# A selective-scan mixer: y sums one unit later, a shorter prelude, outputs by halves of the tokens, idle transposes in TensorE's waits, and GpSimd's extra steps spread out

## What was changed

- y sums: up to unit 19, TensorE adds the product of unit u-2 in unit u, and from unit 20 on that of unit u-1 again. From unit 2 on the C row is spread behind the sums instead of ahead of them.
- Prelude: the first chunk of z is no longer projected in it but among the lazy ones. ScalarE copies the high rows of xd, GpSimd takes the rest of the split, and VectorE's part of it is gone; ScalarE loads the table for Exp before it copies xd.
- GpSimd's extra steps for the backward direction: the two additions of a constant go to ScalarE, the others are made in units 8, 10, 12 and 14.
- The halves in which y is summed and gated are halves of the tokens (of all channels) instead of halves of the columns. All products of the forward output are issued inside the loop, and the last products go block by block.
- Transposes whose result nobody reads (`hold_clock`) are added on TensorE: 8 before the spread of the maximum, 33 instead of 24 and 6 instead of 4 around the first norm, 3 and 8 in the prelude, 20 before the loop, 16 and 14 in its first two units.

```diff
--- before.py
+++ after.py
@@ -50,6 +50,8 @@
 SLOTS = EARLY + MIDDLE + LATE
 W1_SLOTS = SLOTS + 1
 
+HOLD_TOP, HOLD_NORM, HOLD_HT = 8, 33, 6
+HOLD_XD, HOLD_DT, HOLD_B, HOLD_UNITS = 3, 8, 20, {0: 16, 1: 14}
 HOLD_FIRST, HOLD_SECOND, HOLD_LAST = {4: 20, 3: 20}, {4: 20, 3: 20}, (20, 6, 4)
 LAST_CHUNKS = 2
 X_COLS = CORES * KC * T
@@ -436,6 +438,8 @@
                 pe.wait_ge(own_used, 1)
                 for k in range(CH):
                     mix(k)
+                pe.wait_ge(acc_used, 2)
+                hold_clock(nc, mem, 5, HOLD_TOP)
                 pe.wait_ge(top, 1)
                 nc.tensor.transpose(bank(mem, 6, 128, 1), mem.one_max, mem.ident).then_inc(spread, 1)
                 pe.wait_ge(top, 2)
@@ -449,7 +453,7 @@
                     mix(k)
 
                 pe.wait_ge(quantised, 1)
-                hold_clock(nc, mem, 7, 24)
+                hold_clock(nc, mem, 7, HOLD_NORM)
 
                 pe.wait_ge(normed, 2)
                 for half in range(2):
@@ -458,17 +462,19 @@
                                                    mem.ident[0:BLK, 0:BLK])
                     last.then_inc(cols_made, 1)
 
-                hold_clock(nc, mem, 7, 4)
+                hold_clock(nc, mem, 7, HOLD_HT)
 
 
 Y_BANK, B_BANK, C_BANK, IN_BANK = (0, 6), 2, 3, 4
-PRELUDE = ([("u", d, c) for d in range(2) for c in range(CH)] + [("z", 0, 0), ("xd", 0, 0)] + [("dt", 0, c) for c in range(CH)])
-
-READERS = {"u": "v", "z": "a", "xd": "v", "dt": "av"}
-
-LAZY = ([("z", 0, 1), ("z", 0, 2), ("xd", 1, 0)] + [("dt", 1, c) for c in range(CH)] + [("z", 1, c) for c in range(CH)])
+PRELUDE = ([("u", d, c) for d in range(2) for c in range(CH)] + [("xd", 0, 0)] + [("dt", 0, c) for c in range(CH)])
+
+READERS = {"u": "v", "xd": "a", "dt": "av"}
+
+LAZY = ([("z", 0, c) for c in range(CH)] + [("xd", 1, 0)] + [("dt", 1, c) for c in range(CH)] + [("z", 1, c) for c in range(CH)])
 LAZY_BANK = 6
-PE_LAZY = {3: (2,), 5: (3, 4), 6: (5,), 12: (6, 7), 13: (8,)}
+PE_LAZY = {1: (2,), 3: (3,), 5: (4, 5), 6: (6,), 12: (7, 8), 13: (9,)}
+LATE_SUMS = 20
+OUTPUT_UNITS = tuple(range(NS + 2, 2 * NS - 1)) + (NS + 8, NS + 10, NS + 12)
 SKIP_UNITS = {8: (0, 0), 10: (0, 1), NS + 4: (1, 0), NS + 6: (1, 1)}
 
 
@@ -485,6 +491,7 @@
                 "b_made c_made c_kept decayed in_made scanned z_made last_z y_added y_whole zeroed gate1 gated out_made "
                 "ve_chain rest").split()))
         UNITS = 2 * NS
+        TH = T // 2
 
         def job(*what):
             return PRELUDE.index(what)
@@ -505,7 +512,11 @@
             return tile.rearrange("p (b t) -> p b t", t=M)
 
         def half(tile, a):
-            return tile[:, a * HALF:(a + 1) * HALF]
+
+            return chunks(tile)[:, :, a * TH:(a + 1) * TH]
+
+        def y_half(d, a):
+            return bank(mem, Y_BANK[d] + a, HALF).rearrange("p (c t) -> p c t", c=CH)
 
         def lazy(*what):
             return LAZY.index(what)
@@ -595,8 +606,8 @@
                     for a in range(2):
                         if u == UNITS - 1:
 
-                            pe.wait_ge(last_z_made, CH - 1 + a)
-                        last = nc.tensor.matmul(bank(mem, Y_BANK[d] + a, HALF), mem.ident, half(mem.flow[u % FLOWS], a), start=n == 0, stop=n == NS - 1)
+                            pe.wait_ge(last_z_made, a + 1)
+                        last = nc.tensor.matmul(y_half(d, a), mem.ident, half(mem.flow[u % FLOWS], a), start=n == 0, stop=n == NS - 1)
                         if n == NS - 1:
                             last.then_inc(y_whole, 1)
                     if n < NS - 1:
@@ -604,8 +615,8 @@
 
                 def add_skip(d, a):
 
-                    pe.wait_ge(skip_ready, d * CH + CH - 1 + a)
-                    nc.tensor.matmul(bank(mem, Y_BANK[d] + a, HALF), mem.ident, half(mem.gated[d], a), start=False, stop=False)
+                    pe.wait_ge(skip_ready, (d + 1) * CH)
+                    nc.tensor.matmul(y_half(d, a), mem.ident, half(mem.gated[d], a), start=False, stop=False)
 
                 def residual(i):
 
@@ -615,12 +626,18 @@
 
                 def out_product(d, c, i):
 
-                    pe.wait_ge(gated, 2 * d + (1 if c == 0 else 2))
+                    pe.wait_ge(gated, 2 * d + i // 2 + 1)
                     step = nc.tensor.matmul(out_psum(i), mem.gated[d][:, c * T + i * BLK:c * T + (i + 1) * BLK],
                                             mem.mix_wT[:, d, c, :], start=False,
                                             stop=d == 1 and c == CH - 1, skip_group_check=True)
                     return step
 
+                def sums_due(u):
+
+                    if u < LATE_SUMS:
+                        return range(max(u - 2, 0), max(u - 1, 0))
+                    return range(u - 2 if u == LATE_SUMS else u - 1, u)
+
                 def first_output(k):
 
                     if k < NBLK:
@@ -630,41 +647,44 @@
 
                 for j in range(len(PRELUDE)):
                     project(j)
-
-                for c in range(2):
+                    if j == job("xd", 0, 0):
+                        hold_clock(nc, mem, 0, HOLD_XD)
+                hold_clock(nc, mem, 0, HOLD_DT)
+
+                for k, c in enumerate((1, 2)):
                     pe.wait_ge(act_freed, freed(job("dt", 0, c), "a"))
                     pe.wait_ge(ve_freed, freed(job("dt", 0, c), "v"))
-                    project_lazy(c)
+                    project_lazy(k)
 
                 spread_b(0)
                 spread_c(0)
+                hold_clock(nc, mem, 0, HOLD_B)
+                outputs = 0
                 for u in range(UNITS):
                     if u + 1 < UNITS:
                         spread_b(u + 1)
-                        spread_c(u + 1)
+                        if u < 2:
+                            spread_c(u + 1)
                     for k in PE_LAZY.get(u, ()):
                         project_lazy(k)
-                    if u == 1:
-
-                        pe.wait_ge(act_freed, freed(len(PRELUDE) - 1, "a"))
-                        pe.wait_ge(ve_freed, freed(len(PRELUDE) - 1, "v"))
-                    if u == NS + 1:
-
-                        pe.wait_ge(lazy_freed, len(LAZY))
-                    if u > 0:
-                        add_y(u - 1)
+                    hold_clock(nc, mem, 0, HOLD_UNITS.get(u, 0))
+                    for v in sums_due(u):
+                        if v == NS:
+
+                            pe.wait_ge(lazy_freed, len(LAZY))
+                        add_y(v)
+                    if 2 <= u < UNITS - 1:
+                        spread_c(u + 1)
                     if u in SKIP_UNITS:
                         add_skip(*SKIP_UNITS[u])
-                    if NS + 1 < u < UNITS - 1:
-                        first_output(u - NS - 2)
+                    for _ in range(OUTPUT_UNITS.count(u)):
+                        first_output(outputs)
+                        outputs += 1
+                assert outputs == (1 + CH) * NBLK
                 add_y(UNITS - 1)
 
-                for k in range(NS - 3, (1 + CH) * NBLK):
-                    first_output(k)
                 for i in range(NBLK):
-                    out_product(1, 0, i)
-                for i in range(NBLK):
-                    for c in range(1, CH):
+                    for c in range(CH):
                         step = out_product(1, c, i)
                     if i % 2 == 1:
 
@@ -683,12 +703,8 @@
                     nc.scalar.activation(chunk(mem.u[d], c), chunk(mem.u[d], c), ACT.Silu).then_inc(silu_done, 1)
 
                 def silu_gate(d, c):
-                    if (d, c) == (0, 0):
-                        act.wait_ge(made, job("z", 0, 0) + 1)
-                        nc.scalar.activation(chunk(mem.gate[0], 0), bank(mem, job_bank("z", 0, 0), T), ACT.Silu).then_inc(act_freed, 1)
-                    else:
-                        act.wait_ge(lazy_made, lazy("z", d, c) + 1)
-                        nc.scalar.activation(chunk(mem.gate[d], c), lazy_bank("z", d, c), ACT.Silu).then_inc(lazy_freed, 1)
+                    act.wait_ge(lazy_made, lazy("z", d, c) + 1)
+                    nc.scalar.activation(chunk(mem.gate[d], c), lazy_bank("z", d, c), ACT.Silu).then_inc(lazy_freed, 1)
 
                 def keep_z(c):
 
@@ -710,8 +726,7 @@
                         xd_psum = lazy_bank("xd", 1, 0)[0:XD]
                     nc.scalar.activation(mem.xd[d][SPLIT:XD], xd_psum[SPLIT:XD], ACT.Copy).then_inc(xd_kept, 1)
                     nc.scalar.activation(mem.split[d], xd_psum[0:SPLIT], ACT.Copy).then_inc(high_kept, 1)
-                    if d == 1:
-                        nc.scalar.activation(mem.xd[1][0:SPLIT], xd_psum[0:SPLIT], ACT.Copy).then_inc(lazy_freed, 1)
+                    nc.scalar.activation(mem.xd[d][0:SPLIT], xd_psum[0:SPLIT], ACT.Copy).then_inc((act_freed, lazy_freed)[d], 1)
 
                 def skip(d, c):
 
@@ -739,6 +754,17 @@
                     else:
                         act.wait_ge(sized, CH)
```

(63 more changed lines are left out.)

## The computation

```python
def fake_quant(x, scale):
    q = jnp.clip(jnp.round(x / scale), -128.0, 127.0) * scale
    return q

def tok(x, w, b):                    # x (64, 3, 96, 96), w (192, 3, 16, 16)
    w_q = fake_quant(w, max_abs_per_channel(w) / 127 + 1e-12)
    y = conv(x, w_q, stride 16) + b  # 36 tokens of 192 an image
    return fake_quant(y, max(abs(y)) / 127 + 1e-12)   # one maximum over all images

def _mamba(h, in_w, conv_w, conv_b, xproj_w, dt_w, dt_b, A_log, D, out_w):
    xz = h @ in_w.T
    u, z = jnp.split(xz, 2, axis=-1)                  # D_INNER 384
    u = silu(causal_conv4(u) + conv_b)
    x_dbl = u @ xproj_w.T
    dt, Bm, Cm = jnp.split(x_dbl, [DT_RANK, DT_RANK + D_STATE], axis=-1)   # 12, 16, 16
    dt = jax.nn.softplus(dt @ dt_w.T + dt_b)
    A = -jnp.exp(A_log)

    def step(hst, inp):
        u_t, dt_t, B_t, C_t = inp
        dA = jnp.exp(dt_t[:, :, None] * A)
        hst = hst * dA + (dt_t * u_t)[:, :, None] * B_t[:, None, :]
        y = jnp.einsum('bdn,bn->bd', hst, C_t)
        return (hst, y)
    ...
    y = jnp.swapaxes(ys, 0, 1) + u * D
    y = y * jax.nn.silu(z)
    return y @ out_w.T

def attn(x, ...):
    h = _layernorm(x, ln_w, ln_b)
    fwd_out = _mamba(h, ...)
    bwd_out = _mamba(h[:, ::-1], ...)[:, ::-1]
    return x + jnp.concatenate([fwd_out, bwd_out], axis=-1) @ proj_w.T + proj_b

def ffn(x, phi, scale, w1, b1, w2, b2):               # 64 soft experts, hidden 768
    logits = jnp.einsum('bmd,dnp->bmnp', l2norm(x), scale * l2norm(phi))
    d, c = softmax over tokens, softmax over experts
    xs = jnp.einsum('bmd,bmnp->bnpd', xn, d)
    h = gelu(jnp.einsum('bnpd,ndh->bnph', xs, w1) + b1)
    ys = jnp.einsum('bnph,nhd->bnpd', h, w2) + b2
    return jnp.einsum('bnpd,bmnp->bmd', ys, c)

h = tok(x, ...)
h = _layernorm(h + attn(h, ...))
out = _layernorm(h + ffn(h, ...))
```

## The kernel as it stood

| | |
|---|---|
| time before, median of 3 runs | 376.09 us (374.73 to 376.71) |
| time of the profiled execution | 378.04 us |
| its span on the slowest core (core 4) | 376.3 us |
| spans of the 8 cores | 369.9 to 376.3 us |
| TensorE matmul busy (of core 4's span) | 303.5 us (81%) |
| VectorE busy | 208.8 us (55%) |
| ScalarE busy | 113.8 us (30%) |
| GpSimd busy | 92.5 us (25%) |
| moved by DMA | 86.89 MB, mean 231 GB/s |

### One profiled run, no edit

One profiled execution on the slowest core, in us unless ns is written; L12 is line 12 of the kernel. 1 busy time (PEld: TensorE's weight loads), 2 busy tenths in 40 slices (PEclk: granted clock), 3 DMA queues, 4 the chain that ended last, 5 costly groups with the idle time before them and its releaser, 6 DMA issues. The chain is left out here.

```text
span 376.3 us, 5941 instructions; the slowest of 8 cores (369.9 to 376.3 us)
## 1 busy us (share of the span) xinstructions
PE 303.5 (81%) x2379; PEld 170.9 (45%) x2379; DVE 208.8 (55%) x327; ACT 113.8 (30%) x248; POOL 92.5 (25%) x71
## 2 busy tenths in 40 slices
PE   1898777963885968787788999899999949699983
PEld 1764346741332433333357535444454514457552
DVE  5799987589999699999957321121221111011113
ACT  1100023589985757675502300100000000000012
POOL 1000333013679997566612000000000000000000
PEclk9999999695899899999999789999999987789999
DMA  7999400899998041300005999999999999999960
GB/s 185 295 336 242 92 0 2 250 307 326 345 345 311 1 170 82 127 0 0 0 0 180 316 326 329 344 347 337 347 336 343 344 343 301 341 340 335 347 243 24
DMA packets 12036, 86.89 MB, mean 231 GB/s; under 512 B 1580, under 2 KB 2332, under 8 KB 3368
## 3 DMA queue, kind: packets, MB, share of 16 engines
q1 hardware_dynamic: 11852, 86.39, 70.1%
q10 hardware_dynamic: 156, 0.11, 0.1%
HBM read 86.27 MB, written 0.22 MB: 230 GB/s over the span
## 5 line engine op out<-in xcount | busy, mean ns | idle before, releaser
L842 POOL TENSOR_TENSOR flow<-flow,c_row 128x864 f32<-128x864 f32 x31 | 62.4, 2015 | 31.2 <-DVE flow L964 30.7
L599 PE MATMUL psum<-flow,ident 128*128 128x432 f32 x128 | 57.2, 572 | 14.7 <-POOL flow L842 14.0
L964 DVE TENSOR_TENSOR_SCAN flow<-decay,psum 128x864 f32<-128x864 f32 x32 | 62.5, 1953 | 1.1
L1386 DVE TENSOR_TENSOR share<-psum,owner 128x288 f32<-128x288 f32 x16 | 7.3, 457 | 77.1 <-PE psum L1289 77.1
L762 ACT ACTIVATE decay<-dt,a_neg 128x280 f32<-128x280 f32 x96 | 43.5, 518 | 17.4 <-DVE flow L964 12.9
L1340 ACT ACTIVATE ys<-psum 128x192 f32<-128x192 f32 x16 | 5.3, 331 | 139.1 <-PE psum L1281 139.1
L599 PEld LDWEIGHTS psum<-flow,ident 128*128 128x128 f32 x128 | 22.7, 196 | 35.9 <-POOL flow L842 21.0
L950 DVE TENSOR_TENSOR psum<-dtu,psum 128x864 f32<-128x864 f32 x32 | 34.0, 1061 | 5.9 <-PE psum L579 2.9
L1235 PE MATMUL psum<-early_slots,xs 128*16 128x384 f32 x252 | 33.9, 521 | 0.4 <-PEq L1041 0.4
L1368 DVE COPY rows<-psum 128x384 f32<-128x384 f32 x16 | 8.9, 558 | 41.7 <-PE psum L1235 41.7
L1289 PE MATMUL psum<-ys,share 128*72 128x192 f32 x128 | 25.0, 340 | 7.2 <-ACT ys L1340 7.2
(11 more groups left out here) (221 smaller groups left out, 395.5 us busy)
## 6 DMA issues: line engine op xcount, KB each, us to landing
early_slots<-in_experts SPq DMA_DIRECT2D x42, 1152.0 KB, 29.2
late_slots<-in_experts SPq DMA_DIRECT2D x12, 1152.0 KB, 20.5
middle_slot<-in_experts SPq DMA_DIRECT2D x6, 1152.0 KB, 28.3
early_slots<-in_x_rest SPq DMA_DIRECT2D x4, 1512.0 KB, 20.1
w_slot<-in_experts SPq DMA_DIRECT2D x2, 1152.0 KB, 35.7
late_slots<-in_experts SPq DMA_DIRECT2D x2, 768.0 KB, 34.7
pack<-in_pack SPq DMA_DIRECT2D x1, 1201.5 KB
early_slots<-in_x_own SPq DMA_DIRECT2D x1, 864.0 KB, 8.4
```

The source lines that it names most:

```text
L599: last = nc.tensor.matmul(bank(mem, Y_BANK[d] + a, HALF), mem.ident, half(mem.flow[u % FLOWS], a), start=n == 0, stop=n == NS - 1)
L842: nc.gpsimd.tensor_tensor(chunks(mem.flow[u % FLOWS]), chunks(mem.flow[u % FLOWS]), mem.c_row[u % C_ROWS].unsqueeze(1).broadcast_to([128, ...
L964: nc.vector.tensor_tensor_scan(tile[:, order], mem.decay[u % DECAYS][:, order], in_psum()[:, order], 0.0, ALU.mult, ALU.add).then_inc(scan ...
```

## A guess before measuring

Each core's mixer chain, which does not wait for DMA, was taken to bound the kernel, with expert weights streaming behind it. Gains of 0.9 + 1.7 + 1.0 = 3.6 us, about 4.9 with the slowest core's clock, gave 371.2 us, range 368.7 to 374.4.

## On the chip

The kernel needs nearly the same time, 0.48% more.

| | before | changed |
|---|---|---|
| median time | 375.95 us (20 runs) | 377.14 us (20 runs) |
| ratio, with its 95% interval | | 1.0048 (1.0032 to 1.0064) |
| time of the profiled execution | 378.04 us | 377.49 us |
| spans of the 8 cores in it | 369.9 to 376.3 us | 371.2 to 375.1 us |

What follows compares the result with a forecast made beforehand.

Steps and rivals of the forecast that it cites:

- the three gains of the forecast: Prelude 0.9 us, loop net 1.7 us and tail 1.0 us, together 3.6 us saved on every core.
- ScalarE's table load moved into a wait saves 0.9 us of the prelude: Prelude: the 1.28 us table load moves into ScalarE's wait for xd, one 0.4 us copy replaces it; 0.9 us saved.
- More transposes before the mixer keep the clock, 2.2 us on the core that lost it: Prelude: transposes ahead of the first four projections hold clock 1.00 instead of 0.50; about 2.2 us, only where lost.
- Later sums and spread steps of GpSimd remove the 2.86 us gap at unit 12: Loop: VectorE's one gap, 2.86 us, its B row behind a y sum that waits for overloaded GpSimd, goes.
- dtu of the backward direction behind the product of unit 14 costs 1.0 us: Loop: dtu is made about 7.3 us after unit 14 begins, unit 16 wants it after 6.3; 1.0 us lost.
- 0.2 us at unit 20: Loop: two y sums and a skip in unit 20 may cost 0.2 us.
- Three fewer output products behind the last sum, 1.0 us: Tail: 12 instead of 15 TensorE products of 0.336 us each remain behind the last y sum; 1.0 us saved.
- So the loop gets 1.7 us shorter: Loop, net: the 2.86 us gap removed, less 1.0 us for dtu and 0.2 us in unit 20; 1.7 us saved.
- the way to the slow side: Prelude and loop: transposes at 1.2 GHz delay B rows, GpSimd's later steps stall; about 377.5 us; chance of slower 0.04.
- A shift of the mixer's end reaches the kernel's end one to one: Mixer's end: the experts' last weight slots load only after it, so its shift reaches the kernel's end in full.
- The slowest core carries more, so 4.9 us instead of 3.6: Whole kernel: slowest core gains most of up to 2.2 us more, then another becomes slowest; about 4.9 of 376.1 us.

## Review

### Why the prediction was wrong

371.2 us (368.7 to 374.4) was forecast, faster by 1.3%; measured were 377.14 us, slower by 0.5% (ratio 1.0048, 1.0032 to 1.0064). One term was left out, and it is about as large as the three gains of the forecast added up (3.6 us).

The main cause is the C row, which TensorE now spreads behind the y sums. With that row alone put back ahead of the sums the kernel took 374.47 us, ratio 0.9953 (0.9929 to 0.9976); in the old kernel that move alone gave 380.09 us, ratio 1.0094 (1.0067 to 1.0122). Both ways it is worth about 3.5 us. The prediction priced the order of the B row and the sums and never mentioned the C row. The C row's last reader, GpSimd, has time; but its first reader is ScalarE, which copies it out in program order, ahead of the decay and of the steps that free PSUM for TensorE's projections. The copy in unit 6 came behind a wait of 1.06 us for TensorE, TensorE then waited 2.41 us for ScalarE instead of 0.57, and VectorE got its B row 2.1 us late on the slowest core (1.8 to 3.6 over the cores). The same circle closes around the last z projection and delays unit 15: on the slowest core TensorE waited 1.92 us for ScalarE, the sums behind that took 2.64 us, and VectorE was idle for 2.70 us. The work that the change adds to ScalarE is not the main cause: the old kernel with the C row moved has none of it and stalls alike. The Trainium skill says, in "TensorE: Matmul & The Clock Gate", section "The mechanism", that matrix products start and end strictly in program order; the trace agrees, since the B row of unit 8, which could have been made from 106.7 us on, when VectorE had used the one before, started at 110.33 us, right behind the sums and the C row.

Point by point:

- *ScalarE's table load moved into a wait saves 0.9 us of the prelude.* Right: on the five cores that had kept their clock it went from 18.47 to 17.59 us, and on one of them the first size of dt comes 0.9 us earlier in the stage.
- *More transposes before the mixer keep the clock, 2.2 us on the core that lost it.* The size was too small: the prelude became 17.6 us on every core, and what the lost clock had cost is 21.45 less 18.47, 3.0 us, on that core and 1.4 to 1.5 on two others. No run takes these transposes out alone, but the traces bear the mechanism out: in the six profiled kernels that have them all 48 cores took 17.6 us, in the two that have not 7 of 16 cores took 1.3 to 3.0 us longer than the rest.
- *Later sums and spread steps of GpSimd remove the 2.86 us gap at unit 12.* Right: in the changed kernel no core stalls there any more. The gap was there on three cores; the other five had lost as much in several short ones at units 10 to 17, and those went too.
- *dtu of the backward direction behind the product of unit 14 costs 1.0 us.* Right: GpSimd is the releaser of unit 16, 1.1 to 1.2 us late on all cores, and with that step one unit earlier (and the C row ahead, the loop's transposes out) the stall is gone.
- *0.2 us at unit 20.* Not seen: that unit takes 0.3 us over the usual time before and after.
- *Three fewer output products behind the last sum, 1.0 us.* Right: the tail went from 11.48 to 10.48 us, and the stretch of these products from 5.04 to 4.12 us.
- *So the loop gets 1.7 us shorter.* This step failed: it got 4.0 us longer, 101.47 to 105.47 on the mean core. The prediction had put the C row's new place at nothing, without a reason. Beside the C row, the idle transposes of the first units took part: they ran behind a wait of TensorE and took 2.84 us for 14 on the slowest core, whose clock fell there, and delayed unit 3 by a mean of 1.0 us; on a core that kept its clock there the 14 took 1.69 us and unit 3 was in time. Without them the kernel took 377.5 us, ratio 1.0021 (0.9992 to 1.0051), and the loop of the mean core 104.12 us, 1.35 less; by the time alone no gain is shown. The prediction had transposes at 1.2 GHz and GpSimd's later steps as the way to the slow side, with 377.5 us. Both came, 1.0 and 1.2 us, but they are less than the gaps that went; the time came near by chance, for the larger share had another cause.
- *A shift of the mixer's end reaches the kernel's end one to one.* It holds roughly: the mixer's mean length moved by +1.4, -1.9 and +4.3 us in the changed kernel, in the one with the C row put back, and in the old one with the C row moved, and the time by +1.8, -1.8 and +3.5 us by their ratios.
- *The slowest core carries more, so 4.9 us instead of 3.6.* Not seen: in the best kernel tried, with three parts of the change undone, the mixer's mean length fell by 2.1 us and the time by 2.7, so 0.6 us more where 1.3 were counted.

The clock carries much of the loss. Behind the wait of 2.3 to 2.4 us the y sums took 2.8 to 3.3 us instead of 1.72, at a granted clock near 0.50, 1.2 GHz. What the wait costs without the clock can be read from cores that kept it. In the old kernel with only the C row moved, two cores had the same wait of 2.31 us, sums of 1.72 us behind it, and the B row of unit 8 0.2 us late; on the six whose clock fell it was 1.4 to 2.5 us late. At unit 15 of the changed kernel the two cores whose clock had not fallen there were 0.9 and 1.0 us late, the other six 2.4 to 2.6. With 8 idle products laid into that wait and 6 into the one of unit 13, and nothing else changed, the kernel took 374.62 us, ratio 0.9977 (0.9957 to 0.9998), although the projections came as late as before. The same page of the Trainium skill, section "Why this matters for your kernels", advises against idle gaps between bursts of products if the rate is to hold. The trace agrees on the three cores of the changed kernel whose sums became slow only behind the wait; the gap there was 2.3 to 2.4 us, shorter than the page names, and the measurement decides. The two cores of the old kernel kept the clock behind such a gap, so it doesn't bring the fall every time. On the other five cores of the changed kernel the y sums ahead of the wait already took 2.2 to 3.1 us, with no wait of more than 1.24 us just ahead of them, and why the clock fell there is open.

With the C row ahead of the sums, no idle transposes in the loop and dtu one unit earlier the kernel took 372.85 us, ratio 0.9929 (0.9903 to 0.9955): prelude and tail keep their gain, and the loop is at 101.97 us. It does not come down to the 99.8 us of the prediction's sum: unit 4 stalls by a mean of 1.7 us and units 13 and 14 by 1.5 together. How these come about was seen, but no run takes them away. TensorE waits up to 2.6 us for a C row that ScalarE has not yet copied out, in units in which ScalarE loads tables, and its sums behind that run at 1.2 GHz. The changed kernel, with the C row behind the sums, doesn't stall at units 4 and 13, so ahead of these two its place seems the better one. Where TensorE makes the last projections of dt and z it is the worse one, and units 8 and 15 stall; a kernel that chooses the place unit by unit was not tried.

### What to carry to other kernels

When an instruction moves back in one engine's order, price it at its first reader, not at its last: ask what else that reader has queued behind it, and whether the engine that sends it waits for that. A circle of two in-order engines makes a short delay into a wait of both. And in a stage where TensorE is only partly busy, a new wait can cost twice, once as itself and once by the clock behind it; look at the granted clock of the stretch, not only at the wait. Here a wait of 2.3 us cost 0.2 us where the clock held, and 1.4 to 2.5 us where it fell.

### What the runs showed of the hardware

- TensorE's clock can fall in the middle of a stage without a long wait. On core 6 of the changed kernel the y sums of unit 5 were slow already, 2.67 us, when TensorE had last waited 1.24 us; the granted clock was 1.00 from 98 to 100 us, 0.82 to 102 and 0.50 to 104:

```profile
99.30 0.28 PE L590 MATMUL psum<-split,pick 96*128 96x288 bf16 x1 [1.24 <-DVE psum L976]
99.51 1.23 PE L567 MATMUL psum<-xd,dt_wT 12*128 12x288 f32 x4
100.67 2.67 PE L610 MATMUL psum<-flow,ident 128*128 128x432 f32 x4
```

- Cores that ran the same program lost the clock in different units, so stalls of 0 to 3.6 us stand side by side in one execution. A mean over all cores, part by part, followed the time; the spans of the slowest cores (376.3 us before, 375.1 after) did not.
- An fp32 product of this kernel counts as two instructions in the trace (22 products, 44 rows), an fp32 transpose as one (20 and 20). An idle product of 80 columns took 0.26 us (5.67 us for 22, the first of them at 1.2 GHz), an idle transpose of 128 columns 0.12 us at 2.4 GHz (2.35 us for 20); with 22 idle products in a wait of 2.3 us the mean stall at unit 8 grew from 2.8 to 4.0 us.
